# Attention in two groups of eight key blocks, each weighed right behind its own scores, instead of four groups of four weighed one group later

## The chip, the cores and the metric

The kernel runs on one core of one Trainium2 chip. The metric is device time in microseconds, the median of several runs.

## What is computed

One transformer block over x of shape (4, 2048, 256): a layer norm, an attention of 16 heads with 16 dimensions each, and a mixture of experts (one shared, eight routed, two chosen by each token), both added to x. The change touches the attention alone. With 4 batches and 16 heads it is computed for 64 (batch, head) pairs, called heads below:

```python
q_hel = einsum('bshd,hed->bshe', qh, Whel) + bhel        # 64 features, 32 pairs
qn, kn = scramble(l2norm(pairs(q_hel))), scramble(l2norm(pairs(k_hel)))
helical = einsum('bhpsc,bhptc->bhst', qn, kn) / 32
dot = einsum('bshd,bthd->bhst', qh, kh) / sqrt(16)
attn = softmax(0.5 * dot + 0.5 * helical, axis=-1)
out = einsum('bhst,bthd->bshd', attn, vh) @ Wo.T + bo
```

## The kernel before

The kernel has three stages one behind the other: tokens (layer norm, projections, experts), attention, and projection. The attention stage has no planner: each engine has its own instruction list, written out by hand, for a pair of heads, and runs it in a loop (`Fori`, 30 times, with the first and the last pair written out). Semaphores tie the lists together, and every engine executes its list in order.

For a head n of 2048 queries and 2048 keys, the keys lie in 16 blocks of 128 (`tb`), and the queries in two halves of 1024. **TensorE** computes a score half (`score`, line 828) with four matmuls of 512 columns, two with `rows_a` and two with `rows_b`, into one of three PSUM buffers of 1024 columns (`BUF[k] = k % 3`). **ScalarE** takes each score half by one Exp of 128x1024 (`exp`, line 783) into `probs`, which holds eight key blocks. TensorE then multiplies the probabilities by the values and a column of ones (`weigh`, line 840), in four column strips of 32 in the same PSUM bank `ps_o`. A score half k can only start when the Exp of the half that last used its buffer, three halves earlier, is done.

In the kernel before, a head has NG = 4 groups of GROUP = 4 key blocks, so 8 score halves to a group. Behind the scores of group g TensorE weighs group g-1; behind those of group 0 it weighs group 3 of the head before.

Beside this the features of the next heads are prepared:

- TensorE makes eight helical products for each head (`helical`, line 852), 0 to 3 for Q and 4 to 7 for K, all through the one bank `ps_h`. Each must wait until VectorE has copied the one before it out (`take`, line 947, which counts `hel_out`). Four for K of head n+1 stand between the scores of group 0, behind every second half; four for Q of head n+2 between those of group 3.
- VectorE makes squares, their sum and a floor of them (`norm`, lines 951 to 963); ScalarE a Ln and an Exp of that (`prepare`, lines 789 and 794); VectorE a Newton step and the product (`feature`, lines 967 to 980); and a high and a low part (`split`, lines 986 and 988). SP's queue then copies them into `rows_a` and `rows_b` of the next head by DMA (`place`, six for Q and six for K, line 710).
- For a shift of each query's scores, a sample of them is computed on TensorE in two parts of eight short matmuls (`maxima`, line 869). They borrow score buffer 2 behind group 0 (part 0) and behind group 1 (part 1). Ahead of part 0 TensorE waits until all eight helical products of head n+1 are copied out. VectorE reduces each part (`take_maxima`, line 999); TensorE waits for that before it uses the buffer again. Behind group 2 TensorE turns the result (`turn_maxima`, line 877), VectorE splits it (`split_maxima`, lines 1011 and 1013, which count `shift_done`) and SP's queue loads it into `rows_b` (`load_shift`, line 718). The next head's first score waits for all places (`placed`) and for this load (`shift_in`).
- When a head's last weighing is done, VectorE evacuates `ps_o` (`evacuate`, line 1039) and adds to a size check (`measure`, lines 1044 and 1047). SP stores the result (`store_o`, line 722) and loads the rows, sources, values and weights of later heads.

A second copy of the stage, `every_key=True`, is skipped unless that size check fails.

Of the kernel before, what the change touches and what calls it, by code (L numbers as in the profile page):

```python
# [38 lines left out]
LOG_SHIFT = 8.0 * float(np.log(2.0))  # L39
GROUP = 4  # L40

# [560 lines left out]
def attention(nc, a, every_key):  # L602

    run = "again_" if every_key else ""
    with ExitStack() as ctx:
# [56 lines left out]
        BACK = [next(d for d in range(1, 9) if (BUF[k - d] if d <= k else BUF[HALVES + k - d]) == BUF[k]) for k in range(HALVES)]  # L662
        SPARE_BUF = 2
        SPARE_LAST = max(k for k in range(HALVES) if BUF[k] == SPARE_BUF)
        SPARE_NEXT = min(k for k in range(HALVES) if BUF[k] == SPARE_BUF)
        MAX_PARTS = TB * KEY_GROUPS if every_key else 2
# [4 lines left out]
        with nc.Block() as block:  # L671

            @block.sync
            def _(sp):
# [101 lines left out]
            def _(act):  # L776
# [3 lines left out]
                def exp(n, g, k):  # L780
                    tb, half = GROUP * g + k // 2, k % 2
                    act.wait_ge(scores_ready, n * PER_HEAD + g * HALVES + k + 1)
                    act.activation(probs[:, tb % (2 * GROUP), half * HALF:(half + 1) * HALF], ps_s[:, BUF[k], :], ACT.Exp,  # L783
                                   scale=0.125).then_inc(exp_done, 1)
# [27 lines left out]

# [6 lines left out]
            def _(pe):  # L819
# [12 lines left out]
                def weigh(n, s, g):  # L832
# [4 lines left out]
                    for tb in range(g * GROUP, (g + 1) * GROUP):  # L837
                        pe.wait_ge(exp_done, n * PER_HEAD + 2 * tb + 2)
                        for c in range(4):
                            mm = pe.matmul(ps_o[32 * c:32 * c + 32, :], v_ones[:, s, tb, :], probs[:, tb % (2 * GROUP), c * 512:(c + 1) * 512],  # L840
                                           start=(tb == 0), stop=(tb == TB - 1), tile_position=(0, 32 * c))
                    mm.then_inc(pv_done, 1)

                def helical(h, e):
                    w, chunk, mine = HELICAL[e]
                    if chunk == mine == 0:
                        pe.wait_ge(src_in[w], (h + 1) * SRC_IN)
                        if w == Q:
                            pe.wait_ge(hel_w_in, (h + 1) * 16)
                            wait(pe, shift_done, h)  # L850
                    wait(pe, hel_out, h * NHEL + e)
                    pe.matmul(ps_h, hel_w[:, mine, :], src[w][:, chunk * 512:(chunk + 1) * 512], start=True, stop=True).then_inc(hel_ready, 1)  # L852

                def maxima(h, s, uses, part):

                    if part == 0:
                        pe.wait_ge(rows_in[s], uses * ROWS_IN)
                        pe.wait_ge(hel_out, (h + 1) * NHEL)
                    q, k = rows_b[Q][s][HX:HX + 3 * D, :], rows_b[K][s][HX:HX + 3 * D, :]
# [5 lines left out]
                    else:  # L865
                        sample = k.rearrange("r (b t) -> r b t", b=TB)[:, :, 0:P // TB]
                        for r in range(TB // 2):
                            blk = part * (TB // 2) + r
                            mm = pe.matmul(ps_s[:, SPARE_BUF, r * P:(r + 1) * P], q[:, blk * P:(blk + 1) * P], sample,  # L869
                                           start=True, stop=True)  # L870
                    mm.then_inc(max_ready, 1)

                def turn_maxima(h):

                    pe.wait_ge(best_ready, h + 1)
                    pe.wait_ge(hel_out, (h + 1) * NHEL)
                    pe.matmul(ps_h[0:TB, 0:P], best[:, :], a["ident_sb"][:, :], start=True, stop=True).then_inc(shift_ready, 1)

                def all_maxima(h, s, uses, n, g):

                    if every_key:
                        for part in range(MAX_PARTS if g == 0 else 0):
                            maxima(h, s, uses, part)
                    else:
                        if n is not None:
                            pe.wait_ge(exp_done, n * PER_HEAD + g * HALVES + SPARE_LAST + 1)
                        elif g == 1:
                            pe.wait_ge(max_taken, 1)
                        maxima(h, s, uses, g)

                for e in range(NHEL):
                    helical(0, e)
                all_maxima(0, 0, 1, None, 0)
                all_maxima(0, 0, 1, None, 1)
                turn_maxima(0)
                for e in range(NHEL // 2):
# [37 lines left out]
            def _(dve):  # L934
# [55 lines left out]
                def take_maxima(h, part):  # L990
# [5 lines left out]
                    else:  # L996
                        half = TB // 2
                        dve.wait_ge(max_ready, h * MAX_PARTS + part + 1)
                        dve.tensor_reduce(row_max[:, 0, part * half:(part + 1) * half],  # L999
                                          ps_s[:, SPARE_BUF, :].rearrange("p (r t) -> p r t", r=half), AX.X, ALU.max).then_inc(max_taken, 1)  # L1000

# [62 lines left out]
                def pair(i, first, last):  # L1064
                    for s in range(2):
                        n = i * 2 + s
                        more = not (last and s == 1)
                        if more:
                            takes(n + 1, K)
                            take_maxima(n + 1, 0)  # L1070
                            square_own(n + 1, K)
                            square_mate(n + 1, K)
                        if not (first and s == 0):
                            evacuate(n - 1, 1 - s, i + s - 1)
                            measure(n - 1, 1 - s)
                        if more:
                            copy_v(n + 1, 1 - s, i + 1 + s)
                            add_squares(n + 1, K)
                            floor_norm(n + 1, K)
                            feature(n + 1, Q)  # L1080
                            take_maxima(n + 1, 1)
                            best_of_maxima(n + 1)
                            split(n + 1, Q)
                            feature(n + 1, K)
                            split(n + 1, K)
                            split_maxima(n + 1, 1 - s, i + 1)
                        if not last:
                            takes(n + 2, Q)
                            norm(n + 2, Q)

# [179 lines left out]
```

## Time and profile before

| what | value |
|---|---|
| median of 3 runs | 4169.6 us (4163.63 to 4169.62) |
| profiled execution, its own time | 4166.45 us |
| its span, first to last instruction | 4164.7 us |
| TensorE busy | 3865.6 us (93%) |
| VectorE busy | 2582.2 us (62%) |
| ScalarE busy | 2645.6 us (64%) |
| mean granted TensorE clock | 0.977 |

Busy times are shares of the whole span. Matmuls overlap in the pipeline, so the sum over groups of instructions is more than the busy time, and the spacing of two starts tells what a matmul costs, not its duration. The attention stage lies between about 750 and 4000 us.

### The profile page before, as it was taken

The numbers are of one execution on the slowest core, as the hardware profiler recorded it, in microseconds if no ns is written. First come the engines' busy times: TensorE is split into PE (matmuls) and PEld (weight loads), VectorE is DVE, ScalarE is ACT, GpSimd is POOL, SyncE is SP. The second block draws the span as 40 slices with busy tenths as digits, with TensorE's granted clock in tenths as the row PEclk, the third lists the DMA queues.
The fourth block names the chain that finished last, engine by engine and source line by source line (L and its number), as shares of the span: only waits on it lengthen the run. The fifth ranks groups of instructions, "written<-read, shape, count | busy, mean of one in ns | idle before, by whom it ended". The sixth has DMA issues, their size and how long they took to land. (4 is left out here: it accounts for less than half of the span.)

```text
span 4164.7 us, 62963 instructions
## 1 busy us (share of the span) xinstructions
PE 3865.6 (93%) x21986; PEld 2650.7 (64%) x21986; DVE 2582.2 (62%) x3443; ACT 2645.6 (64%) x2914; POOL 107.9 (3%) x59
## 2 busy tenths in 40 slices
PE   3999999499999999999999999999999999999955
PEld 2887888366666666666666666666666666666634
DVE  4666665566666666666666666666666666666512
ACT  2555555277677777677777777777777776776720
POOL 0111111000000000000000000000000000000000
PEclk9999999699999999999999999999999999999988
DMA  6565655355544544444455545544444455545336
GB/s 194 181 204 176 202 182 184 80 109 110 109 105 104 107 103 104 101 103 100 102 110 109 110 102 106 107 101 105 103 100 100 105 110 109 108 100 108 84 104 238
DMA packets 263184, 508.35 MB, mean 122 GB/s; under 512 B 68659, under 2 KB 157521, under 8 KB 252625
## 3 DMA queue, kind: packets, MB, share of 16 engines
q1 hardware_dynamic: 254642, 498.79, 50.0%
q10 hardware_dynamic: 8448, 8.39, 0.6%
q8 instruction: 50, 0.82, 0.1%
q14 instruction: 44, 0.35, 0.0%
HBM read 188.40 MB, written 116.26 MB: 73 GB/s over the span
## 5 line engine op out<-in xcount | busy, mean ns | idle before, releaser
L783 ACT ACTIVATE sb_probs<-ps_attention 128x1024 f32<-128x1024 f32 x2048 | 1970.0, 1027 | 931.8 <-PE ps_attention L828 879.2
L828 PE MATMUL ps_attention<-sb_qa,sb_ka 128*128 128x512 f32 x4096 | 1315.0, 402 | 4.3 <-DMA sb_qb<-sb_shift_lo 4.3
L828 PE MATMUL ps_attention<-sb_qb,sb_kb 114*128 114x512 f32 x4096 | 1289.0, 396 | 0.0
L828 PEld LDWEIGHTS ps_attention<-sb_qa,sb_ka 128*128 128x128 f32 x4096 | 756.0, 189 | 375.5 <-issue 217.7
L840 PE MATMUL ps_attention<-sb_probs,sb_v_ones 128*32 128x512 f32 x8192 | 942.5, 595 | 0.0
L828 PEld LDWEIGHTS ps_attention<-sb_qb,sb_kb 114*128 114x128 f32 x4096 | 775.8, 189 | 180.5
L840 PEld LDWEIGHTS ps_attention<-sb_probs,sb_v_ones 128*32 128x32 f32 x8192 | 289.9, 109 | 455.5 <-issue 327.0
L947 DVE COPY sb_q_own<-ps_attention 128x512 f32<-128x512 f32 x128 | 88.5, 691 | 405.4 <-PE ps_attention L852 405.4
L999 DVE TENSOR_REDUCE sb_row_max<-ps_attention 128x8 f32<-128x1024 f32 x128 | 156.4, 1222 | 77.9 <-PE ps_attention L869 77.9
L947 DVE COPY sb_k_mate<-ps_attention 128x512 f32<-128x512 f32 x128 | 88.6, 692 | 179.5 <-PE ps_attention L852 179.5
L947 DVE COPY sb_q_mate<-ps_attention 128x512 f32<-128x512 f32 x128 | 88.5, 691 | 178.5 <-PE ps_attention L852 178.5
L869 PE MATMUL ps_attention<-sb_kb,sb_qb 48*128 48x128 f32 x1024 | 143.7, 282 | 54.0 <-DVE sb_k_mate L947 47.9
L869 PEld LDWEIGHTS ps_attention<-sb_kb,sb_qb 48*128 48x128 f32 x1024 | 125.0, 189 | 105.4 <-DVE sb_k_mate L947 73.5
L370 PE MATMUL ps_tokens<-sb_xt_hi,sb_w_hi 128*128 128x512 f32 x416 | 172.4, 414 | 14.8 <-ACT sb_hid L306 8.1
L306 ACT ACTIVATE sb_hid<-ps_tokens,sb_b_sb 128x512 f32<-128x512 f32 x144 | 99.1, 688 | 123.2 <-PE ps_tokens L370 120.8
L947 DVE COPY sb_k_own<-ps_attention 128x512 f32<-128x512 f32 x128 | 88.5, 692 | 141.2 <-PE ps_attention L852 141.2
L370 PE MATMUL ps_tokens<-sb_xt_hi,sb_w_lo 128*128 128x512 f32 x416 | 167.9, 404 | 0.0
L370 PE MATMUL ps_tokens<-sb_xt_lo,sb_w_hi 128*128 128x512 f32 x416 | 167.8, 403 | 0.0
L388 PE MATMUL ps_tokens<-sb_w_hi,sb_hid_hi 128*128 128x256 f32 x576 | 167.1, 290 | 0.0
L392 PE MATMUL ps_tokens<-sb_w_hi,sb_hid_lo 128*128 128x256 f32 x576 | 162.4, 282 | 0.8 <-DVE sb_hid_lo L513 0.8
L389 PE MATMUL ps_tokens<-sb_w_lo,sb_hid_hi 128*128 128x256 f32 x576 | 161.9, 281 | 0.0
L1165 PE MATMUL ps_project<-sb_wo,sb_normed 128*128 128x256 f32 x256 | 78.3, 473 | 80.8 <-DVE sb_normed L1181 80.8
(130 smaller groups left out, 4126.8 us busy)
## 6 DMA issues: line engine op xcount, KB each, us to landing
sb_ka<-sb_k_high SPq DMA_DIRECT2D x256, 256.0 KB, 4.9
sb_gate_b<-GS SPq DMA_DIRECT2D x32, 1024.0 KB, 6.3
sb_qa<-sb_q_high SPq DMA_DIRECT2D x128, 256.0 KB, 3.5
sb_qa<-sb_q_low SPq DMA_DIRECT2D x128, 256.0 KB, 4.7
sb_qb<-sb_q_high SPq DMA_DIRECT2D x128, 256.0 KB, 5.6
sb_kb<-sb_k_low SPq DMA_DIRECT2D x128, 256.0 KB, 6.0
sb_q_src<-QE SPq DMA_DIRECT2D x128, 128.0 KB, 5.5
sb_k_src<-KE SPq DMA_DIRECT2D x128, 128.0 KB, 2.5
```

The lines of the kernel that those rows point to most:

```text
L306: act.activation(hid[:, (j * NX + e) % RING, :], ps_a[:, e % 2, :], ACT.Silu, bias=a["b1_sb"][:, e:e + 1]).then_inc(silu_done, 1)
L370: mm = pe.matmul(out, lhs[l](c), rhs[r](c), start=(k == 0), stop=(k == len(terms) - 1))
L388: pe.matmul(out, hid_hi[:, e, s * P:(s + 1) * P], w2_hi[:, e, :], start=(e == 0), stop=False)
L389: pe.matmul(out, hid_hi[:, e, s * P:(s + 1) * P], w2_lo[:, e, :], start=False, stop=False)
L392: pe.matmul(out, hid_lo[:, e, s * P:(s + 1) * P], w2_hi[:, e, :], start=False, stop=False)
L783: act.activation(probs[:, tb % (2 * GROUP), half * HALF:(half + 1) * HALF], ps_s[:, BUF[k], :], ACT.Exp, scale=0.125).then_inc(exp_done, 1)
L828: mm = pe.matmul(ps_s[:, BUF[k], c * 512:(c + 1) * 512], rows[K][s][0:depth, tb * P:(tb + 1) * P], rows[Q][s][0:depth, at:at + 512], start ...
L840: mm = pe.matmul(ps_o[32 * c:32 * c + 32, :], v_ones[:, s, tb, :], probs[:, tb % (2 * GROUP), c * 512:(c + 1) * 512], start=(tb == 0), sto ...
L869: mm = pe.matmul(ps_s[:, SPARE_BUF, r * P:(r + 1) * P], q[:, blk * P:(blk + 1) * P], sample, start=True, stop=True)
L947: dve.tensor_copy(dst[:, chunk * 512:(chunk + 1) * 512], ps_h).then_inc(hel_out, 1)
L999: dve.tensor_reduce(row_max[:, 0, part * half:(part + 1) * half], ps_s[:, SPARE_BUF, :].rearrange("p (r t) -> p r t", r=half), AX.X, ALU.m ...
L1165: mm = pe.matmul(ps[:, t % 2, s // 2, (s % 2) * E:(s % 2 + 1) * E], normed[:, t % 2, c, s * P:(s + 1) * P], wo[:, c, :], start=(c == 0), s ...
```

## The change

- GROUP goes from 4 to 8: a head has two groups of 16 score halves. `probs` keeps its size (eight key blocks), which is now one group instead of two.
- TensorE weighs group g right behind the scores of group g, not one group later. The weighing left over at the very end is gone.
- Both parts of `maxima` stand behind group 0 and borrow buffers 1 and 2, each behind a wait for the last Exp from that buffer. The wait for all eight takes ahead of part 0 is gone. Scores 1 and 2 of group 1 wait until VectorE has reduced them.
- The four Q products of head n+2 and `turn_maxima` now stand in and behind group 1, the last one.
- VectorE's list is reordered: evacuation first; the four K takes spread between the steps of Q's features; then Q's split, K's norm, both reductions, K's features, with the four Q takes of head n+2 spread between them, and Q's norm; `split_maxima` last.
- ScalarE prepares K of head n+1 behind group 0 and Q of head n+2 behind group 1, one group ahead of before; Q of head 1 is prepared ahead of the first score.
- SP stores the result of the head before ahead of the wait for `v_ones_ready` and the loads of values, K source and weights.

```diff
-GROUP = 4
+GROUP = 8
...
-        probs = sb("probs", [P, 2 * GROUP, S])
+        probs = sb("probs", [P, GROUP, S])
...
-        SPARE_BUF = 2
+        SPARE = (1, 2)
+        SPARE_LAST = [max(k for k in range(HALVES) if BUF[k] == buf) for buf in SPARE]
+        SPARE_NEXT = {min(k for k in range(HALVES) if BUF[k] == buf): part for part, buf in enumerate(SPARE)}
...   SP
+                        if not (first and s == 0):
+                            store_o(n - 1, 1 - s)
+                        if not last:
                             sp.wait_ge(v_ones_ready, n + 1)
                             load_v(n + 2, s)
                             sp.wait_ge(hel_ready, (n + 2) * NHEL)
                             load_src(n + 2, K)
                             load_hel_w(n + 2)
-                        if not (first and s == 0):
-                            store_o(n - 1, 1 - s)
...   ScalarE
+                prepare(1, Q)
...
-                            if g < 2 and not (last and s == 1):
-                                prepare(n + 1, (Q, K)[g])
+                            if g == 0 and not (last and s == 1):
+                                prepare(n + 1, K)
+                            if g == 1 and not last:
+                                prepare(n + 2, Q)
...   TensorE
                     if part == 0:
                         pe.wait_ge(rows_in[s], uses * ROWS_IN)
-                        pe.wait_ge(hel_out, (h + 1) * NHEL)
+                        if every_key:
+                            pe.wait_ge(hel_out, (h + 1) * NHEL)
...
-                                if more and not every_key and g in (1, 2) and k == SPARE_NEXT:
-                                    pe.wait_ge(max_taken, (n + 1) * MAX_PARTS + g)
+                                if more and not every_key and g == 1 and k in SPARE_NEXT:
+                                    pe.wait_ge(max_taken, (n + 1) * MAX_PARTS + SPARE_NEXT[k] + 1)
                                 score(n, s, g, k)
-                                if more and g == 0 and k % 2:
+                                if more and g == 0 and k % 2 and k < NHEL:
                                     helical(n + 1, NHEL // 2 + k // 2)
-                                if not last and g == NG - 1 and k % 2:
+                                if not last and g == 1 and k % 2 and k < NHEL:
                                     helical(n + 2, k // 2)
-                            if more and g in (0, 1):
-                                all_maxima(n + 1, 1 - s, i + 1 + s, n, g)
-                            if more and g == 2:
-                                turn_maxima(n + 1)
-                            if g > 0:
-                                weigh(n, s, g - 1)
-                            elif not (first and s == 0):
-                                weigh(n - 1, 1 - s, NG - 1)
+                            if more and g == 0:
+                                for part in range(MAX_PARTS):
+                                    if not every_key:
+                                        pe.wait_ge(exp_done, n * PER_HEAD + SPARE_LAST[part] + 1)
+                                    maxima(n + 1, 1 - s, i + 1 + s, part)
+                            if more and g == 1:
+                                turn_maxima(n + 1, (n + 2) * NHEL + (0 if last else NHEL // 2))
+                            weigh(n, s, g)
...
-                weigh(NH - 1, 1, NG - 1)
...   VectorE
-                        if more:
-                            takes(n + 1, K)
-                            take_maxima(n + 1, 0)
-                            square_own(n + 1, K)
-                            square_mate(n + 1, K)
                         if not (first and s == 0):
                             evacuate(n - 1, 1 - s, i + s - 1)
                             measure(n - 1, 1 - s)
                         if more:
                             copy_v(n + 1, 1 - s, i + 1 + s)
-                            add_squares(n + 1, K)
-                            floor_norm(n + 1, K)
-                            feature(n + 1, Q)
+                            take(n + 1, 4)
+                            square_rough(n + 1, Q)
+                            take(n + 1, 5)
+                            ratio(n + 1, Q)
+                            take(n + 1, 6)
+                            newton(n + 1, Q)
+                            take(n + 1, 7)
+                            unit(n + 1, Q)
+                            split(n + 1, Q)
+                            norm(n + 1, K)
+                            take_maxima(n + 1, 0)
                             take_maxima(n + 1, 1)
                             best_of_maxima(n + 1)
-                            split(n + 1, Q)
-                            feature(n + 1, K)
+                            square_rough(n + 1, K)
+                            ratio(n + 1, K)
+                            newton(n + 1, K)
+                        if not last:
+                            take(n + 2, 0)
+                        if more:
+                            unit(n + 1, K)
+                        if not last:
+                            take(n + 2, 1)
+                        if more:
                             split(n + 1, K)
+                        if not last:
+                            take(n + 2, 2)
+                            take(n + 2, 3)
+                            norm(n + 2, Q)
+                        if more:
                             split_maxima(n + 1, 1 - s, i + 1)
-                        if not last:
-                            takes(n + 2, Q)
-                            norm(n + 2, Q)
```

## Rows read from the trace of the kernel before

**Rows 1.** The page: the span, TensorE's granted clock in 40 slices.

```profile
span 4164.7 us, 62963 instructions
...
PEclk9999999699999999999999999999999999999988
```

**Rows 2.** Busy time by stretch; columns PE, PEld, DVE, ACT, POOL, granted clock, DMA share, GB/s.

```profile
830.00:3940.00 3110.00, 3061.23 (x17581) 1987.06 (x17570) 2036.12 (x2307) 2217.06 (x2273) 0.00 (x0) 1.00 0.49 105
```

**Rows 3.** Waits, 830 to 3940 us: us in total, times, longest.

```profile
ACT sb_probs L783 <- PE ps_attention L828: 836.0, 250, 3.9
...
PE ps_attention L869 <- DVE sb_k_mate L947: 47.0, 60, 0.8
```

**Rows 4.** Timeline of TensorE over one head: start, us, instruction (merged), idle before.

```profile
2003.84 0.72 PE L828 MATMUL ps_attention<-sb_qa,sb_ka 128*128 128x512 f32 x2
...
2005.80 0.40 PE L852 MATMUL ps_attention<-sb_k_src,sb_hel_w 98*128 98x512 f32 x1
...
2012.10 0.40 PE L852 MATMUL ps_attention<-sb_k_src,sb_hel_w 98*128 98x512 f32 x1
2013.28 1.11 PE L869 MATMUL ps_attention<-sb_kb,sb_qb 48*128 48x128 f32 x8 [0.78 <-DVE sb_k_mate L947]
2014.32 3.64 PE L840 MATMUL ps_attention<-sb_probs,sb_v_ones 128*32 128x512 f32 x32
2017.89 0.73 PE L828 MATMUL ps_attention<-sb_qa,sb_ka 128*128 128x512 f32 x2
...
2053.75 0.72 PE L828 MATMUL ps_attention<-sb_qa,sb_ka 128*128 128x512 f32 x2
```

**Rows 5.** The same at the last head, where nothing else stands between scores and weighing.

```profile
3968.62 3.64 PE L840 MATMUL ps_attention<-sb_probs,sb_v_ones 128*32 128x512 f32 x32
3972.19 0.73 PE L828 MATMUL ps_attention<-sb_qa,sb_ka 128*128 128x512 f32 x2
...
3979.86 3.64 PE L840 MATMUL ps_attention<-sb_probs,sb_v_ones 128*32 128x512 f32 x32
...
3991.10 7.07 PE L840 MATMUL ps_attention<-sb_probs,sb_v_ones 128*32 128x512 f32 x64
```

**Rows 6.** Timeline of ScalarE, single instructions of one group and what follows it.

```profile
2019.12 1.03 ACT L783 ACTIVATE sb_probs<-ps_attention 128x1024 f32<-128x1024 f32 x1 [3.68 <-PE ps_attention L828]
...
2025.66 1.02 ACT L783 ACTIVATE sb_probs<-ps_attention 128x1024 f32<-128x1024 f32 x1
...
2026.58 1.05 ACT L789 ACTIVATE sb_k_rough<-sb_k_mate 128x1024 f32<-128x1024 f32 x1
2027.66 1.15 ACT L794 ACTIVATE sb_k_rough<-sb_k_rough,sb_log_shift 128x1024 f32<-128x1024 f32 x1
```

**Rows 7.** Timeline of VectorE in the same head.

```profile
2006.23 0.69 DVE L947 COPY sb_k_own<-ps_attention 128x512 f32<-128x512 f32 x1 [0.78 <-PE ps_attention L852]
...
2012.54 0.69 DVE L947 COPY sb_k_mate<-ps_attention 128x512 f32<-128x512 f32 x1 [1.41 <-PE ps_attention L852]
...
2018.12 0.69 DVE L1039 COPY sb_o_sb<-ps_attention 128x512 f32<-128x512 f32 x1 [0.20 <-PE ps_attention L840]
...
2020.48 1.22 DVE L959 TENSOR_TENSOR sb_k_mate<-sb_k_work,sb_k_mate 128x1024 f32<-128x1024 f32 x1
2021.73 0.69 DVE L963 TENSOR_SCALAR sb_k_mate<-sb_k_mate 128x1024 f32<-128x1024 f32 x1
```

**Rows 8.** Timeline of SP's queue: start and us of each issue.

```profile
2041.85 0.76 SPq L718 DMA_DIRECT2D sb_qb<-sb_shift_hi x1
2042.66 0.66 SPq L718 DMA_DIRECT2D sb_qb<-sb_shift_lo x1
```

**Rows 9.** The source view of line 718, 830 to 3940 us.

```profile
DMA to landing us min/median/max: 4.7/5.2/5.7
```

**Rows 10.** VectorE ahead of the first head.

```profile
778.55 1.22 DVE L999 TENSOR_REDUCE sb_row_max<-ps_attention 128x8 f32<-128x1024 f32 x1
781.83 1.23 DVE L999 TENSOR_REDUCE sb_row_max<-ps_attention 128x8 f32<-128x1024 f32 x1 [2.06 <-PE ps_attention L869]
```

More of the change, by code:

```diff
@@ L662, in attention @@
         BACK = [next(d for d in range(1, 9) if (BUF[k - d] if d <= k else BUF[HALVES + k - d]) == BUF[k]) for k in range(HALVES)]
-        SPARE_BUF = 2
-        SPARE_LAST = max(k for k in range(HALVES) if BUF[k] == SPARE_BUF)
-        SPARE_NEXT = min(k for k in range(HALVES) if BUF[k] == SPARE_BUF)
+        SPARE = (1, 2)
+        SPARE_LAST = [max(k for k in range(HALVES) if BUF[k] == buf) for buf in SPARE]
+        SPARE_NEXT = {min(k for k in range(HALVES) if BUF[k] == buf): part for part, buf in enumerate(SPARE)}
         MAX_PARTS = TB * KEY_GROUPS if every_key else 2
@@ L782, in exp @@
                     act.wait_ge(scores_ready, n * PER_HEAD + g * HALVES + k + 1)
-                    act.activation(probs[:, tb % (2 * GROUP), half * HALF:(half + 1) * HALF], ps_s[:, BUF[k], :], ACT.Exp,
+                    act.activation(probs[:, tb % GROUP, half * HALF:(half + 1) * HALF], ps_s[:, BUF[k], :], ACT.Exp,
                                    scale=0.125).then_inc(exp_done, 1)
@@ L839, in weigh @@
                         for c in range(4):
-                            mm = pe.matmul(ps_o[32 * c:32 * c + 32, :], v_ones[:, s, tb, :], probs[:, tb % (2 * GROUP), c * 512:(c + 1) * 512],
+                            mm = pe.matmul(ps_o[32 * c:32 * c + 32, :], v_ones[:, s, tb, :], probs[:, tb % GROUP, c * 512:(c + 1) * 512],
                                            start=(tb == 0), stop=(tb == TB - 1), tile_position=(0, 32 * c))
@@ L849, in helical @@
                             pe.wait_ge(hel_w_in, (h + 1) * 16)
+                            if every_key:
+                                wait(pe, max_taken, h * MAX_PARTS)
+                        else:
                             wait(pe, shift_done, h)
@@ L868, in maxima, with turn_maxima @@
                             blk = part * (TB // 2) + r
-                            mm = pe.matmul(ps_s[:, SPARE_BUF, r * P:(r + 1) * P], q[:, blk * P:(blk + 1) * P], sample,
+                            mm = pe.matmul(ps_s[:, SPARE[part], r * P:(r + 1) * P], q[:, blk * P:(blk + 1) * P], sample,
                                            start=True, stop=True)
                     mm.then_inc(max_ready, 1)
-                def turn_maxima(h):
+                def turn_maxima(h, helicals):
                     pe.wait_ge(best_ready, h + 1)
-                    pe.wait_ge(hel_out, (h + 1) * NHEL)
+                    pe.wait_ge(hel_out, helicals)
                     pe.matmul(ps_h[0:TB, 0:P], best[:, :], a["ident_sb"][:, :], start=True, stop=True).then_inc(shift_ready, 1)
[L879 to L889, printed above, removed]
                 for e in range(NHEL):
                     helical(0, e)
-                all_maxima(0, 0, 1, None, 0)
-                all_maxima(0, 0, 1, None, 1)
-                turn_maxima(0)
+                for part in range(MAX_PARTS):
+                    maxima(0, 0, 1, part)
+                turn_maxima(0, NHEL)
+                pe.wait_ge(shift_done, 1)
                 for e in range(NHEL // 2):
@@ L908, in pair @@
                             for k in range(HALVES):
-                                if more and not every_key and g in (1, 2) and k == SPARE_NEXT:
-                                    pe.wait_ge(max_taken, (n + 1) * MAX_PARTS + g)
+                                if more and not every_key and g == 1 and k in SPARE_NEXT:
+                                    pe.wait_ge(max_taken, (n + 1) * MAX_PARTS + SPARE_NEXT[k] + 1)
                                 score(n, s, g, k)
-                                if more and g == 0 and k % 2:
+                                if more and g == 0 and k % 2 and k < NHEL:
                                     helical(n + 1, NHEL // 2 + k // 2)
-                                if not last and g == NG - 1 and k % 2:
+                                if not last and g == 1 and k % 2 and k < NHEL:
                                     helical(n + 2, k // 2)
-                            if more and g in (0, 1):
-                                all_maxima(n + 1, 1 - s, i + 1 + s, n, g)
-                            if more and g == 2:
-                                turn_maxima(n + 1)
-                            if g > 0:
-                                weigh(n, s, g - 1)
-                            elif not (first and s == 0):
-                                weigh(n - 1, 1 - s, NG - 1)
+                            if more and g == 0:
+                                for part in range(MAX_PARTS):
+                                    if not every_key:
[4 more added lines that the diff above has]
+                            weigh(n, s, g)
                 pair(0, True, False)
@@ L999, in take_maxima @@
                         dve.tensor_reduce(row_max[:, 0, part * half:(part + 1) * half],
-                                          ps_s[:, SPARE_BUF, :].rearrange("p (r t) -> p r t", r=half), AX.X, ALU.max).then_inc(max_taken, 1)
+                                          ps_s[:, SPARE[part], :].rearrange("p (r t) -> p r t", r=half), AX.X, ALU.max).then_inc(max_taken, 1)
                 def best_of_maxima(h):
```

1 line of the change is left out of this document (added).

## The prediction

> **What bounds the kernel now.** I read the page first: nearly all of a 4164.7 us span has TensorE's granted clock at nine tenths or more [rows 1]. Its chain of waits only tells of the projection, which is untouched, so I went to the busy time by stretch: from 830 to 3940 us TensorE is busy for 3061 of 3110 us at a granted clock of 1.00, the 2.4 GHz level, while ScalarE has 2217 and VectorE 2036 [rows 2]. TensorE sets the time of attention. So a gain must come from time in which TensorE is held up, and I looked for that in the waits: ScalarE waits 836 us for scores (it has room), and TensorE waits in only one place, ahead of the maxima, for VectorE's copy of the last K product, 60 times [rows 3].
>
> The timeline of one head gives the rest. Its first score starts at 2003.84, the next head's at 2053.75: a head takes 49.91 us [rows 4]. Of that:
>
> - Score halves: the Exps follow TensorE one by one; eight Exps start from 2019.12 to 2025.66, seven steps of 0.934 us [rows 6]. A half costs TensorE 0.934, a matmul of 512 columns a quarter of that, 0.233. 32 halves: 29.88. Eight helical products: 1.87.
> - Weighing: 64 instructions in one piece show 7.07 us, 32 show 3.64; so 32 more cost 3.43 [rows 5]. Four groups: 13.72.
> - Maxima: eight matmuls from 2013.28 to 2014.32, 1.04 [rows 4], two times: 2.08. The turn: about 0.19, an estimate (two short matmuls, a quarter to a half of the product's length each).
> - Changing from scores to weighing and back: in the last head, where nothing stands between, a round of scores and weighing takes 3979.86 - 3968.62 = 11.24 us [rows 5]. Eight halves are 7.47, weighing 3.43: 0.34 is left for each round. The weighing's block from 3968.62 to 3972.19 is 3.57, so 0.14 of this is its end, and the other 0.20 is at the two borders. Four rounds: 1.36.
> - The wait ahead of the maxima: the last K product starts at 2012.10, ends its share at 2012.33, and the maxima start at 2013.28 [rows 4]. Of these 0.95 about 0.09 is a border as above; 0.86 is a stall.
>
> The sum is 29.88 + 1.87 + 13.72 + 2.08 + 0.19 + 1.36 + 0.86 = 49.96, against 49.91 measured. The head is accounted for, and only the last two items are not work.
>
> **The change, part by part.** The number of matmuls, Exps and VectorE operations stays.
>
> *The wait for all takes*: 0.86 us in each of 63 heads that prepare another goes: 54.2 us. What takes its place is a wait for the Exps of halves 13 and 14. The Exp of a half starts about 0.2 to 0.3 after its last matmul and takes 1.03. Half 13 is done 1.87 before the scores end, so its Exp is done 0.6 before they end; half 14's Exp is done 0.3 behind their end, and part 1 needs it 1.1 behind. Neither waits.
>
> *Half as many rounds*: two instead of four, 2 x 0.34 = 0.68 for each of 64 heads: 43.5 us. The trace doesn't show a head of two rounds, so the bounds are 0, if the 0.34 went with something other than the change of work, and 0.68. I take the upper one, as the piece of 64 is in the trace at 7.07, 0.21 less than twice 3.64 [rows 5]. The row shows that each change between full-array scores and strips of 32 columns costs something. The Trainium skill says so too (TensorEngine Tiling (Array Packing), Key Properties: a change of tiling mode, not of tile, drains TensorE). By that rule the whole 0.34 belongs to the round, by a reading of the rows in which it doesn't, only the 54.2 and what follows below would be left.
>
> *Ahead of head 0*: VectorE's second reduction waited 2.06 us for TensorE, which waited for the buffer [rows 10]. With two buffers that wait goes: 2.1 us, once. ScalarE now prepares Q of head 1 ahead of the first Exp; that ends about as the first half is ready, 1 us late at most, and three buffers cover it: 0.
>
> *Weighing right behind its own scores*: key block 0 of a group has long been through Exp when the scores end, and block 7 is needed seven eighths into 6.9 us of weighing, some 6 us behind the scores, when its last Exp is done 1.3 behind. Cost 0, hidden by the seven blocks ahead of it. Groups of four would have had 2.6 us for this.
>
> *Sixteen halves on three buffers*: half k waits for the Exp of half k-3, which is done 1.27 behind the end of k-3, while 1.87 pass; 0.6 of room. ScalarE's spacing is 0.934 behind TensorE, and the Ln behind the last Exp starts 0.92 after it [rows 6], so ScalarE can go at least as fast as TensorE asks. If an Exp held ScalarE for its whole 1.03 us, it would fall behind by 0.09 a half; over the eight halves of a group without products between them that is 0.75, of which the buffers take 0.6 before TensorE feels it. Bounds 0 and 0.2 us a group; I take 0.
>
> *VectorE's new order*, with 0 at the head's first score. TensorE: scores of group 0 with four products until 16.0, maxima until 18.1, weighing until 25.1, scores of group 1 until 41.1, turn 41.2, weighing until 48.4. VectorE: evacuation starts 0.23 behind the weighing's end (2018.12 against 2017.89) and evacuation, measure and values end at 2.6 (2020.48) [rows 4, 7]. The first K product can be taken 0.43 behind its start (2005.80, 2006.23) [rows 4, 7], at 2.4; it is taken at 2.6, done at 3.3, and the second product needs that at 4.1. With a step of 1.25 between the long operations [rows 7] the others are taken at 4.5, 6.6 and 8.7, and the products behind them are not held: the least room is 0.7 us. Q's split ends at 12.5, K's norm at 16.7, the reductions (1.22 each, [rows 10]) at 18.6 and 19.8; scores 1 and 2 of group 1 need them at 26.1 and 27.1. K's Newton step ends at 23.6; then VectorE waits until 27.6 for the first Q product, and with products every 2.1 us K's split ends at 32.3 and Q's norm at 38.9, ahead of the turn at 41.2. All on VectorE is hidden by TensorE's scores.
>
> *ScalarE's prepares* (1.08 + 1.15 [rows 6]) now lie in the weighing of 7 us, where ScalarE has no scores: behind the Exps they end at 44.7, and the next Exp is at 49.6. Cost 0.
>
> *SP*: K's places are issued from 32.4 and land, with times like those of the other DMAs, by about 42; needed at 48.4. The store now stands ahead of the loads of values and K source: evacuation is done at 0.9, the K products it would delay are used a whole head later. 0.
>
> *The shift is what gets late.* It was turned behind group 2, 12 us ahead of the next head; now behind group 1's scores, 7.1 ahead. `shift_done` comes about 1.1 behind the turn, at 42.3; SP's two issues take 1.47 (2041.85 to 2043.32) [rows 8], the second starting at 43.2; landing takes 4.7 to 5.7 from its issue [rows 9], in the queue behind K's places, so at 48.9 at the latest and 48.2 in the middle, against 48.4. In the new order K's places have been issued 6 us before and the queue is empty, so I take the lower side: hidden, with bounds of 0 and 0.5 us a head (32 us in all).
>
> **Sum.** 54.2 + 43.5 + 2.1 = 99.8 us. From the profiled execution's own time of 4166.45 that is 4066.7; it lies 3.15 below the median of the runs, so the prediction is 4070 us. A head would take 49.91 - 0.86 - 0.68 = 48.4 us.
>
> **The rivals.**
>
> 1. *The rounds give nothing back*: the 0.34 belongs to group borders in another way, for instance to refilling after a long piece. Against it is the last head's row. Gain 56.3 us: 4113. Chance 0.07.
> 2. *The shift lands late*, slower side. It has the smallest cover. Each us that it lands behind 48.4 costs 63 us in all. For a loss against before by over 8 us it must be more than 1.7 us late, that is, land more than 7 us behind its issue, which no row of line 718 does (5.7 at most) [rows 9]. If it took 8 us: 2.8 late, 176 us lost, 4070 + 176 = 4246. The Trainium skill has about 2.0 us as the fixed cost of any DMA, mostly the receipt of the last write (DMA: Bandwidth & Descriptors, Anatomy of one DMA), which speaks for a landing at 45. Chance of slower, 0.05; of a small lateness within the bounds, 0.06: 4102.
> 3. *A wait on VectorE in place of the one removed*: the K takes have 0.7 us of room. If the evacuation came 1.5 us later than I have it, the second and third product would each wait, about 0.8 us a head, 50 us: 4120. Chance 0.05.
>
> The forecast itself has 0.75, and its own range is 4062 to 4080: 1 us for the estimates, and the room between the executions before. The whole range is 4061 to 4114, which takes in the first rival and the small lateness. I take 0.2%, 8 us, as what a measurement can tell. Faster: 0.93 (the forecast and rivals 1, 3 and the small lateness); within 0.2%: 0.02, a mixture of stalls that cancels the gain; slower: 0.05.
>
> **What the profile after will show.** A head's period of 48.4 us; no idle time of TensorE ahead of line 869; 128 rounds where there were 256, in pieces of x64 with 7.07 us; Exps in step of 0.934 through sixteen halves; ScalarE's idle time ahead of a group of 5 to 7 us; one wait of 2.06 us less for VectorE ahead of head 0. TensorE waiting at line 828 for a DMA of `sb_qb` from the shift would show rival 2, TensorE waiting at line 852 for VectorE rival 3, and TensorE waiting for ScalarE at line 828 would show that ScalarE doesn't keep up. Any of these in each head makes the prediction wrong.

## The result, and the profile after

The kernel after takes 4059.6 us (median of 4 runs, 4054.66 to 4063.48) against 4168.2 (median of 4, 4163.63 to 4169.62): a ratio of 0.9741 (0.9724 to 0.9758), 108.5 us faster. The forecast was 4070 us in a range of 4061 to 4114. The direction and the mechanism held; the gain was larger than the sum gave, and the time lies 1.4 us below the range. The profiled execution took 4063.48 us of its own.

From the page after; its rows answer to those of [rows 1]:

```profile
span 4061.7 us, 62930 instructions
...
PEclk9999999699999999999999999999999999999978
```

Busy time by stretch (columns as in [rows 2]) and two of the waits of 830 to 3850 us:

```profile
830.00:3840.00 3010.00, 3010.00 (x17593) 2060.11 (x17586) 2001.19 (x2302) 2220.59 (x2276) 0.00 (x0) 1.00 0.49 108
...
ACT sb_probs L784 <- PE ps_attention L832: 715.5, 125, 6.9
DVE sb_o_sb L1035 <- PE ps_attention L844: 394.7, 62, 6.4
```

TensorE is busy for all of 3010 us, and the wait of 60 times in [rows 3] has no successor. The timeline of TensorE over one group, from the head's first score to the first score of its second group:

```profile
2017.25 0.73 PE L832 MATMUL ps_attention<-sb_qa,sb_ka 128*128 128x512 f32 x2
...
2033.31 2.00 PE L877 MATMUL ps_attention<-sb_kb,sb_qb 48*128 48x128 f32 x16
2035.25 7.07 PE L844 MATMUL ps_attention<-sb_probs,sb_v_ones 128*32 128x512 f32 x64
2042.25 0.73 PE L832 MATMUL ps_attention<-sb_qa,sb_ka 128*128 128x512 f32 x2
```

Scores and products take 16.06 us (forecast: until 16.0), weighing 7.00 (7.0), and the maxima 1.94 where twice 1.04 had been counted. A head's period, from the maxima of head 1 to those of head 62, 61 heads on, is (3818.68 - 875.23) / 61 = 48.25 us; the same points before, (3922.45 - 877.47) / 61 = 49.92. VectorE and ScalarE in the same head, then SP's queue just ahead of it, with the source view of line 718 over 830 to 3850 us:

```profile
2019.76 0.68 DVE L943 COPY sb_k_own<-ps_attention 128x512 f32<-128x512 f32 x1
...
2025.95 0.69 DVE L943 COPY sb_k_mate<-ps_attention 128x512 f32<-128x512 f32 x1 [0.28 <-PE ps_attention L859]
...
2034.46 2.36 DVE L995 TENSOR_REDUCE sb_row_max<-ps_attention 128x8 f32<-128x1024 f32 x2 [0.35 <-PE ps_attention L877]
...
2044.66 0.69 DVE L943 COPY sb_q_own<-ps_attention 128x512 f32<-128x512 f32 x1 [3.98 <-PE ps_attention L859]
```

```profile
2018.48 15.96 ACT L784 ACTIVATE sb_probs<-ps_attention 128x1024 f32<-128x1024 f32 x16 [5.16 <-PE ps_attention L832]
2034.34 1.05 ACT L790 ACTIVATE sb_k_rough<-sb_k_mate 128x1024 f32<-128x1024 f32 x1
```

```profile
2011.21 0.55 SPq L718 DMA_DIRECT2D sb_qb<-sb_shift_hi x1
2011.81 0.59 SPq L718 DMA_DIRECT2D sb_qb<-sb_shift_lo x1
...
DMA to landing us min/median/max: 1.8/1.8/3.8
```

Counted from 2017.25, the first and fourth K takes are at 2.5 and 8.7 (forecast 2.6 and 8.7), the reductions at 17.2, the first Q take at 27.4 (27.6). The shift, for which [rows 9] had 4.7 to 5.7 us, issued right behind K's places, now lands 1.8 us after its issue: at 2013.6, 3.6 us ahead of the head that needs it at 2017.25. Ahead of head 0 VectorE's two reductions now follow each other:

```profile
781.32 2.35 DVE L995 TENSOR_REDUCE sb_row_max<-ps_attention 128x8 f32<-128x1024 f32 x2
```

Between the profiled executions the span fell by 103.0 us: 104.5 in attention, from the first score to the end of the last weighing (3190.55 to 3086.03), 2.0 ahead of head 0, less 2.7 by which the tokens stage ended later and 0.9 in the projection, neither of them changed.

### The profile page after: what moved, and what is told of

The parts are those of the page before. It is cut to its first block and busy times, and to the rows that moved or that the text cites. A ratio compares the mean times of both kernels' runs of the same rounds, so it can differ in the third digit from the quotient of the medians.

```text
span 4061.7 us, 62930 instructions
## 1 busy us (share of the span) xinstructions
PE 3814.0 (94%) x21986; PEld 2727.2 (67%) x21986; DVE 2550.2 (63%) x3443; ACT 2645.9 (65%) x2914; POOL 107.9 (3%) x59
## 5 line engine op out<-in xcount | busy, mean ns | idle before, releaser
L832 PEld LDWEIGHTS ps_attention<-sb_qa,sb_ka 128*128 128x128 f32 x4096 | 767.4, 190 | 280.5 <-issue 111.4
L844 PE MATMUL ps_attention<-sb_probs,sb_v_ones 128*32 128x512 f32 x8192 | 916.2, 594 | 0.0
L844 PEld LDWEIGHTS ps_attention<-sb_probs,sb_v_ones 128*32 128x32 f32 x8192 | 355.2, 110 | 450.5 <-issue 271.7
L1035 DVE COPY sb_o_sb<-ps_attention 128x512 f32<-128x512 f32 x64 | 44.2, 691 | 443.2 <-PE ps_attention L844 443.2
L859 PE MATMUL ps_attention<-sb_q_src,sb_hel_w 98*128 98x512 f32 x256 | 104.6, 409 | 41.0 <-DMA sb_q_src<-QE 15.8
L1007 DVE TENSOR_SCALAR sb_shift_hi<-ps_attention 16x128 fp32r<-16x128 f32 x64 | 17.9, 279 | 185.3 <-PE ps_attention L885 185.3
```

The costliest lines, as they stand in the source:

```text
L832: mm = pe.matmul(ps_s[:, BUF[k], c * 512:(c + 1) * 512], rows[K][s][0:depth, tb * P:(tb + 1) * P], rows[Q][s][0:depth, at:at + 512], start ...
```

## The experiments

Each period below is a mean over 61 heads of the run's trace. Four kernels in which TensorE had the same work in the same order and no wait (after, the wait back, and each half of the takes in a row) all came to 48.25 us, where whole times of one kernel spread over some 10 us. So the periods, and not the whole times, carry the argument; several kernels were run once. Ratios are to the kernel before, with their 95% interval.

**The wait for the takes alone.** On the kernel before:

```diff
-                        pe.wait_ge(hel_out, (h + 1) * NHEL)
+                        if every_key:
+                            pe.wait_ge(hel_out, (h + 1) * NHEL)
```

> The kernel before with one line undone: no wait for all eight takes ahead of part 0 of the maxima. Theory A (the stall of 0.86 us a head is that wait and nothing else): the head's period falls from 49.92 to about 49.06 us, the whole kernel by about 54 us, to 4114. Rival B (the stall only moves, to the wait for an Exp or to score 2 of group 1 that waits for VectorE's reduction): a period of 49.9 and 4168.

Measured: 4110.0 us, 0.987 (0.9853 to 0.9886), a period of 49.06 us. The stall of 0.86 is gone whole, and goes nowhere else.

**The wait back, on the kernel after.** The same two lines reversed.

> The kernel after with the wait for all eight takes put back ahead of part 0 of the maxima. Theory A (behind sixteen halves the takes have been over for about 6 us, so the place in the order, not the missing wait, is what frees TensorE): a period of 48.25 us as after, 4060. Rival B (the wait itself costs): 0.86 us a head more, 54 us, 4114.

Measured: 4057.5 us, 0.9738 (0.9722 to 0.9755), 48.25 us. Behind sixteen halves the wait is met before it is asked for. Either the line or the order removes the stall.

**Weighing in pairs, groups of four kept.** On the kernel before:

```diff
-                            if g > 0:
+                            if g % 2:
                                 weigh(n, s, g - 1)
-                            elif not (first and s == 0):
-                                weigh(n - 1, 1 - s, NG - 1)
+                                weigh(n, s, g)
...
-                weigh(NH - 1, 1, NG - 1)
```

> The kernel before, groups of four kept, but the weighings of groups 0 and 1 in one piece behind the scores of group 1, and those of 2 and 3 behind group 3: two pieces of 64 instructions instead of four of 32. The wait for the takes stays. Theory A (time is lost at each change between scores and weighing, 0.34 us a round): two rounds less, a period of 49.92 - 0.68 = 49.24 us, and up to 0.14 less if the first part of the maxima is cheaper between scores than ahead of weighing; 43 to 52 us in all, 4116 to 4125. Rival B (the 0.34 belongs to the start of a group of scores, whatever stands ahead of it): 49.9 us and 4168.

Measured: 4222.8 us, 1.0134 (1.0117 to 1.0151), 1.3% slower. The period has two values: 42 of 61 heads took about 51.34 us and 19 about 49.79. Timeline of TensorE in a slow one, then busy time with the granted clock (the third number from the right):

```profile
2041.71 1.11 PE L869 MATMUL ps_attention<-sb_kb,sb_qb 48*128 48x128 f32 x8 [0.79 <-DVE sb_k_mate L945]
2042.75 0.94 PE L828 MATMUL ps_attention<-sb_qa,sb_ka 128*128 128x512 f32 x2
2043.49 1.05 PE L828 MATMUL ps_attention<-sb_qb,sb_kb 114*128 114x512 f32 x2
2044.34 1.05 PE L828 MATMUL ps_attention<-sb_qa,sb_ka 128*128 128x512 f32 x2
2045.20 1.05 PE L828 MATMUL ps_attention<-sb_qb,sb_kb 114*128 114x512 f32 x2
```

```profile
2041.00:2042.75 1.75, 1.04 (x8) 0.96 (x8) 0.66 (x1) 1.72 (x3) 0.00 (x0) 1.00 0.37 112
2042.75:2044.00 1.25, 1.25 (x5) 1.00 (x5) 1.14 (x1) 1.13 (x1) 0.00 (x0) 0.65 0.59 175
2044.00:2046.00 2.00, 2.00 (x6) 1.57 (x5) 2.00 (x3) 1.02 (x1) 0.00 (x0) 0.50 0.12 39
```

Behind the same stall as in [rows 4], two matmuls take 0.85 us instead of 0.467, at a granted clock of 0.50, the 1.2 GHz level: 1.55 us a head. Without it the period is 49.79, only 0.13 below before, where theory A wanted 0.68 or more. So two rounds less did not give 0.68, and neither expectation had the clock. The theory fell here, or was incomplete.

**Pairs and no wait.** Both edits above together.

> The run of the weighings in pairs again, now without the wait for the takes: the kernel before with both edits and nothing of the reordering of VectorE, ScalarE and SP. In the pairs run the stall of 0.8 us was followed by ten score matmuls in 4.0 us instead of 2.3, the clock below full. Theory A (without that stretch the pairs run would be at 50.86 - 1.67 = 49.19; the stall of 0.86 goes and the low clock with it): 48.3 us a head, 4062, so the reordering is worth nothing by itself. Rival B (the clock falls because of the order of maxima between scores, whatever the stall): 50.0 us a head, 4169.

Measured: 4112.7 us, 0.9877 (0.9861 to 0.9894), 49.08 us, with a granted clock of 1.00: the low clock goes with the stall, as theory A said, but its 48.3 us was missed by 0.8: the pairs give nothing beyond the first run's 49.06. The timeline points at a reason: with no weighing behind them, the first maxima, and the turn as well, now stand between scores.

```profile
2016.01 0.73 PE L828 MATMUL ps_attention<-sb_qa,sb_ka 128*128 128x512 f32 x2
2023.67 0.39 PE L878 MATMUL ps_attention<-sb_ident,sb_best 128*16 128x128 f32 x2
2023.99 0.73 PE L828 MATMUL ps_attention<-sb_qa,sb_ka 128*128 128x512 f32 x2
...
2049.22 0.74 PE L828 MATMUL ps_attention<-sb_qa,sb_ka 128*128 128x512 f32 x2
...
2057.03 1.11 PE L870 MATMUL ps_attention<-sb_kb,sb_qb 48*128 48x128 f32 x8
```

The first matmuls behind a turn or maxima take 0.1 us longer, as they do behind weighing. A helical product among scores (98 rows, 128 columns) costs none of this. This led to theory C: TensorE loses time not for each round but for each change of tile shape, of 128x128 (scores, products), few rows (maxima, 48) and 32 columns (weighing, and the turn with its 16). The block from 2049.22 also takes 7.81 us against 7.66 of the one from 2016.01. That is a wait for ScalarE:

```profile
2049.33 1.23 DVE L998 TENSOR_REDUCE sb_row_max<-ps_attention 128x8 f32<-128x1024 f32 x1 [0.34 <-PE ps_attention L870]
...
2050.06 1.15 ACT L794 ACTIVATE sb_q_rough<-sb_q_rough,sb_log_shift 128x1024 f32<-128x1024 f32 x1
2051.12 1.01 ACT L783 ACTIVATE sb_probs<-ps_attention 128x1024 f32<-128x1024 f32 x1
...
2052.18 0.30 PEld L828 LDWEIGHTS ps_attention<-sb_qa,sb_ka 128*128 128x128 f32 x2 [0.32 <-ACT sb_probs L783]
```

With no weighing behind group 0, `prepare` holds ScalarE until the scores of group 1 are under way. The first Exp of the group ends at 2052.13, and the fourth half, which needs the buffer, starts at 2052.18. VectorE's reduction was done at 2050.56, ahead of the third half, which needs it.

**Four rounds in the kernel after.** `weigh` takes one half of a group's blocks, by its fourth argument.

```diff
+                                if k == 11:
+                                    weigh(n, s, g, 0)
...
-                            weigh(n, s, g)
+                            weigh(n, s, g, 1)
```

> The kernel after, with the weighing of each group cut in two pieces: key blocks 0 to 3 behind score half 11, 4 to 7 behind half 15. The same work in four rounds. Theory A (0.34 us a round): a period of 48.25 + 0.68 = 48.93 us, 43 us more than after, 4103. Rival B (the price is one of groups): 48.25, 4060.

Measured: 4106.7 us, 0.9861 (0.9844 to 0.9877), 48.97 us: 0.71 more for two rounds (0.36 each), four changes. Groups were still of sixteen halves, so rival B is out.

**The parts of the maxima apart.** Part 0, `weigh` of blocks 0 to 3, part 1, `weigh` of blocks 4 to 7 in group 0 of the kernel after:

```diff
                                     maxima(n + 1, 1 - s, i + 1 + s, part)
+                                    if part == 0:
+                                        weigh(n, s, g, 0)
...
-                            weigh(n, s, g)
+                            if g or not more:
+                                weigh(n, s, g, 0)
+                            weigh(n, s, g, 1)
```

> The kernel after, with the two parts of the maxima apart in group 0: part 0, weighing of key blocks 0 to 3, part 1, weighing of blocks 4 to 7. Theory A (0.09 to 0.14 us for each change into strips and 0.24 for each out of them): 0.33 to 0.38 us a head more than after, 48.58 to 48.63. Rival B (what the joined maxima gained was the fill of a piece of short matmuls, about 0.14): 48.39.

Measured: 48.53 us (4072.2 us in one run), 0.28 more for two changes between strips and 48 rows. That is between the two expectations, nearer to theory A's.

```profile
2034.06 1.11 PE L878 MATMUL ps_attention<-sb_kb,sb_qb 48*128 48x128 f32 x8
2035.10 3.64 PE L844 MATMUL ps_attention<-sb_probs,sb_v_ones 128*32 128x512 f32 x32
2038.67 1.10 PE L878 MATMUL ps_attention<-sb_kb,sb_qb 48*128 48x128 f32 x8
2039.70 3.64 PE L844 MATMUL ps_attention<-sb_probs,sb_v_ones 128*32 128x512 f32 x32
```

**The turn among scores.** On the kernel after, `turn_maxima` behind half 11 of group 1 instead of behind half 15.

```diff
+                                if more and g == 1 and k == 11:
+                                    turn_maxima(n + 1, (n + 2) * NHEL + (0 if last else NHEL // 2))
...
-                            if more and g == 1:
-                                turn_maxima(n + 1, (n + 2) * NHEL + (0 if last else NHEL // 2))
```

> The kernel after, with the turn of the maxima (128x16 stationary, a tile of 32 columns as in weighing) among the scores, behind half 11 of group 1, instead of directly ahead of the weighing. Theory C, from the runs so far (time is lost where TensorE's tile shape changes: 128x128 for scores and products, 64 rows for the maxima, 32 columns for turn and weighing; 0.14 to 0.20 us each): two more changes, 48.25 + 0.3 to 0.4 = 48.6 us a head. Theory A as it stood in the prediction (only rounds of scores and weighing count): 48.25 or 0.1 less.

Measured: 48.59 us (4081.8 us in one run), 0.34 more for two changes, with only two short matmuls moved. The prediction's rule, which counts rounds, has no place for this.

**Maxima of 112 rows.**

```diff
+                    if not every_key and uses_own[0]:
+                        q, k = rows_b[Q][1 - s][0:HX + 3 * D, :], rows_b[K][1 - s][0:HX + 3 * D, :]
```

> The kernel after, with the maxima's sixteen matmuls of each later head made from rows 0 to 111 of the current head's tiles instead of rows 64 to 111 of the next head's: 112 rows, so the same tile shape as the scores. The shift is then that of another head, so the output is not the reference's. Theory C (cost by changes of tile shape): the change from scores to maxima goes, three changes to strips and back become two, 0.1 to 0.2 us less, 48.05 to 48.15 a head. Rival E (the cost belongs to short matmuls or to the borders of pieces, not to tile shapes): 48.25, or more if 112 rows load slower than 48.

Measured in the attention stage: 48.06 us, 0.19 less for one change less. With another head's shifts the size check failed, so the second copy of the stage ran as well, and the whole time, 13545 us, says nothing. The rows that answer to 2033.31 and 2035.25 of after:

```profile
2023.34 1.91 PE L881 MATMUL ps_attention<-sb_kb,sb_qb 112*128 112x128 f32 x16
2025.18 7.07 PE L844 MATMUL ps_attention<-sb_probs,sb_v_ones 128*32 128x512 f32 x64
```

**VectorE's takes in a row.** On the kernel after:

```diff
-                            take(n + 1, 4)
-                            square_rough(n + 1, Q)
-                            take(n + 1, 5)
...
+                            takes(n + 1, K)
+                            feature(n + 1, Q)
...
-                        if not last:
-                            take(n + 2, 0)
-                        if more:
                             unit(n + 1, K)
-                        if not last:
-                            take(n + 2, 1)
-                        if more:
                             split(n + 1, K)
                         if not last:
-                            take(n + 2, 2)
-                            take(n + 2, 3)
+                            takes(n + 2, Q)
                             norm(n + 2, Q)
```

> The kernel after, with VectorE's takes no longer spread between the steps of the features: four K takes in a row ahead of Q's features, and K's unit and split ahead of four Q takes in a row. Theory A (VectorE lies wholly under TensorE's scores): 48.25 us a head as after. Rival B (the spreading is what keeps the products from waiting): 0.5 us or more a head, 4090 or more.

Measured: 49.95 us (4162.0 us in one run). Theory A was wrong here and rival B right; the whole gain of the change was gone again. Timelines of VectorE and TensorE:

```profile
2037.11 1.23 DVE L984 TENSOR_TENSOR sb_k_low<-sb_k_own,sb_k_high 128x1024 fp32r<-128x1024 f32 x1
2038.25 0.68 DVE L943 COPY sb_q_own<-ps_attention 128x512 f32<-128x512 f32 x1
```

```profile
2035.30 0.40 PE L859 MATMUL ps_attention<-sb_q_src,sb_hel_w 98*128 98x512 f32 x1
2038.99 0.50 PE L859 MATMUL ps_attention<-sb_q_src,sb_hel_w 98*128 98x512 f32 x1 [1.42 <-DVE sb_q_own L943]
```

The first Q product starts at 2035.30, VectorE is in K's split until 2038.25, and the second product waits with all scores behind it. Each half of this edit was then run alone.

> The kernel after, with only the four K takes in a row ahead of Q's features; the Q takes stay spread. With both in a row the head took 49.95 us, because VectorE came 3 us late to the first Q take. Theory D (two delays add up, each alone is covered): the K takes in a row put VectorE's later list about 3.3 us back, the Newton step of K ends about when the first Q product is ready, and the head takes 48.25 to 48.35 us. Rival (this half is the whole cause): 49.9.

> The kernel after, with only K's unit and split ahead of the four Q takes in a row; the K takes stay spread. Theory D: K's split ends 0.8 us ahead of the first Q product, so 48.25 us a head. Rival (this half is the whole cause): 49.9.

Measured: 48.25 us and 48.25 us (4058.5 and 4059.2 us in one run each). Either half is covered; together they exceed the cover by 1.7 us.

**A late turn.** On the kernel after, the turn behind six of the eight blocks of group 1's weighing.

```diff
+                            weigh(n, s, g, 0)
                             if more and g == 1:
                                 turn_maxima(n + 1, (n + 2) * NHEL + (0 if last else NHEL // 2))
-                            weigh(n, s, g)
+                            weigh(n, s, g, 1)
```

> The kernel after, with the turn of the maxima moved behind six of the eight key blocks of group 1's weighing. It measures how much cover the shift had: in the trace after, the second shift DMA is issued at 2011.81 and lands in 1.8 us, 3.6 us ahead of the next head's first score at 2017.25. The move makes it 5.3 us later. Theory A (TensorE then waits for the landing): 1.7 us of wait and 0.3 us for two more changes of kind, 2.0 us a head, 4186; if the clock falls behind that wait, as in the pairs run, up to 1.7 us a head more, 4290. Rival B (the wait of the first score has room that the trace doesn't show): 48.6 us a head, 4080.

Measured: 4165.3 us, 1.0005 (0.9995 to 1.0014), 49.94 us: 1.69 more a head, 1.60 of it this wait (94.6 us, 59 times):

```profile
2057.75 0.73 PE L832 MATMUL ps_attention<-sb_qa,sb_ka 128*128 128x512 f32 x2 [1.71 <-DMA sb_qb<-sb_shift_lo]
```

The cover of 3.6 us is real, and beyond it, at this one point, the shift costs TensorE's time one for one: 5.3 us later less 3.6 is 1.7. The 0.3 us expected for two more changes did not come, which fits with turn and weighing sharing a tile shape, and the clock stayed at 1.00 behind this wait.

## Why the prediction missed, step by step

- **The wait for the takes, 0.86 us in 63 heads:** right, 49.92 to 49.06 when it alone is removed.
- **Half as many rounds, 0.68 us a head:** the term that was mis-sized; 0.81 was measured. The prediction took 0.68 for the upper bound, so nothing of its range lay beyond it. From the kernel with no wait for the takes to the kernel after the period falls by 49.06 - 48.25 = 0.81. The prediction counted the maxima as 1.04 us of work each, with only one border to the scores. Part of that 1.04 is the change from 48 rows to strips: joined, sixteen matmuls take 1.94, 0.14 less than twice 1.04, and that is the whole difference. Counted in changes of tile shape (32 columns for turn and weighing together), the runs line up:

| kernel | changes in a head | period, us |
|---|---|---|
| before, no wait for the takes | 10 | 49.06 |
| pairs, no wait (0.15 of it a wait for ScalarE) | 9 | 49.08 |
| after, four rounds | 9 | 48.97 |
| after, turn among scores | 7 | 48.59 |
| after, maxima apart | 7 | 48.53 |
| after | 5 | 48.25 |
| after, maxima of 112 rows | 4 | 48.06 |

  From 10 to 4 the period falls by 1.00, 0.17 for each change; against the kernel after, every other row but the pairs has between 0.14 and 0.19, and so have the pairs without their 0.15. Whether the kinds of change differ within that isn't shown. The change removes five. The Trainium skill's rule (TensorEngine Tiling (Array Packing), Key Properties: changing the mode, not the tile, drains TensorE) fits every row of the table. The prediction cited it and then applied it to scores and weighing only; the maxima count too, as their 112 rows in the last row take 0.19 off.
- **The sizes:** 0.13 us more a head than forecast, 63 times, is 8 us. Head 0 gave 1.1 back: its first matmuls ran at half clock for about 5.9 us, before for 3.7. The profiled execution was at 4063.5 against 4066.7 forecast for it. The median is 3.8 below that execution. The prediction had added 3.15 because in three executions of the kernel before the median lay that far above the profiled one; with the fourth it is 1.7, so this was a chance of the sample and not a term of the kernel. Tokens and projection, which no run changed, moved by some us from run to run: the first score starts between 802.1 and 810.8 us over the traces. The range's lower edge, 9 us below the forecast, left too little room for that spread and a mis-sized term together; the term alone would have stayed inside. Why these stages vary stayed open.
- **Ahead of head 0, 2.1 us:** right, 2.0.
- **Sixteen halves on three buffers, weighing behind its own scores, the prepares:** right at 0; TensorE never waits for ScalarE at line 832. The prepares are free because a weighing stands behind each: without one they cost 0.15 us (pairs, no wait).
- **VectorE's order at 0:** right, and its times within 0.2 us where read above, but the cover is thin. The takes in a row cost 1.7 us a head, more than rival 3 had, and the place is the first Q take, not the K takes that the prediction watched.
- **The shift:** right that it is hidden, wrong in how closely. Its landing of 1.8 us without a queue ahead is below both ends of what was taken from [rows 9]: it lands at 44.6, where the sum had 48.2 to 48.9 against a need at 48.4. Rival 2's other figure, a landing at 45 by the Trainium skill (DMA: Bandwidth & Descriptors, Anatomy of one DMA), agrees with the trace, though that section is on DMAs that GpSimd issues, and these are SP's. Rival 2's price of 1 us for 1 us is measured at one point. Rival 1 is refuted by the four rounds.

## What to carry to other kernels

Where TensorE is the bound, list the tile shape of every piece it executes (rows of the contraction and columns of the output; here 98 to 114 rows went with 128, and 16 columns with 32) and count the changes, short pieces included. Here each cost about 0.17 us, and an edit that joined weighing but left short matmuls among the scores saved one change and lost it again to a wait for ScalarE. Then run, or work out, each engine's list against TensorE's with all delays added: two reorderings that were free alone cost 1.7 us a head together. A DMA's landing time read behind a busy queue (5.2 us) is not its time in an empty one (1.8).

## What the runs showed of the hardware that had not been expected

A stall of 0.8 us, the same in two kernels, took the clock from 2.4 to 1.2 GHz in one and not in the other. With scores behind the maxima it fell in 42 of 61 heads and cost 1.55 us each; in the kernel before, with weighing behind the maxima, the granted clock stayed at 1.00 [rows 2], and it did so too behind waits of 1.4 to 1.7 us in the runs with the takes in a row and with the late turn. What sets them apart wasn't tried; the other 19 heads of the same run took 49.79 us with the same order and the same stall. A matmul with a contraction of 112 rows cost TensorE no more than one of 48: sixteen took 1.84 us up to the weighing, against 1.94.
